# Second attention: mask and maximum of a head pair in one VectorE operation over 1500 keys

**Trace summary.** One profiled execution on the slowest core, in us unless ns is written; L12 is line 12 of the kernel. 1 busy time (PEld: TensorE's weight loads), 2 busy tenths in 40 slices (PEclk: granted clock), 3 DMA queues, 4 the chain that ended last, 5 costly groups with the idle time before them and its releaser, 6 DMA issues. The chain is left out here.

```text
span 3846.0 us, 101294 instructions
## 1 busy us (share of the span) xinstructions
PE 3394.4 (88%) x37472; PEld 1939.6 (50%) x37472; DVE 2110.6 (55%) x4807; ACT 1468.1 (38%) x3126; POOL 1419.5 (37%) x1109
## 2 busy tenths in 40 slices
PE   2699989898989899968489999999999999999977
PEld 1365555555555555646234444444444444444467
DVE  6444434343444444423257776776767677777714
ACT  0133333333333333411035555555555555555510
POOL 0445444354444455200154443344334433444100
PEclk7899999898999999978689999999999999999965
DMA  4466666565656666421333444333433443343242
GB/s 122 110 162 148 141 142 141 131 152 124 157 126 159 141 141 155 93 89 39 90 96 102 105 105 105 88 97 105 104 89 98 105 104 92 101 106 88 67 136 67
DMA packets 346452, 434.79 MB, mean 113 GB/s; under 512 B 209880, under 2 KB 249432, under 8 KB 345944
## 3 DMA queue, kind: packets, MB, share of 16 engines
q1 hardware_dynamic: 254040, 404.10, 42.1%
q10 hardware_dynamic: 91904, 23.87, 2.9%
HBM read 165.97 MB, written 33.03 MB: 52 GB/s over the span
## 5 line engine op out<-in xcount | busy, mean ns | idle before, releaser
L1397 DVE CUSTOM_DVE_ANT_0 a_mx<-a_mx,a_mask_f 128x500 f32<-128x500 f32 x1536 | 1001.9, 709 | 491.0 <-PE a_mx L1419 482.7
L1342 ACT ACTIVATE a_probs<-a_ex 128x448 f32<-128x448 f32 x1536 | 727.2, 546 | 679.6 <-PE a_ex L1436 679.6
L986 DVE TENSOR_REDUCE a_neg_max<-a_mx 128x1 f32<-128x1500 f32 x256 | 440.5, 1721 | 677.7 <-PE a_mx L1009 677.7
L931 ACT ACTIVATE a_probs<-a_ex 128x448 f32<-128x448 f32 x768 | 364.0, 550 | 490.9 <-PE a_ex L1021 490.4
L1436 PE MATMUL a_ex<-a_stack_q,a_stack_k 112*128 112x224 bf16 x3072 | 550.6, 260 | 0.0
L1433 PE MATMUL a_ex<-a_i,a_stack_m 120*128 120x448 bf16 x1536 | 550.1, 358 | 0.1
L1075 PE MATMUL a_pj<-a_ctxt,a_w_sb 128*128 128x512 f32 (+1 forms) x768 | 382.5, 621 | 137.7 <-DVE a_identb L954 69.9
L1459 PE MATMUL a_pv<-a_probs,a_v_sb 128*9 128x224 f32 (+1 forms) x6144 | 489.3, 354 | 0.0
L1266 POOL TENSOR_SCALAR a_mask_f<-a_mask_f 128x1500 f32<-128x1500 f32 x32 | 127.6, 3987 | 904.4 <-DMA a_mask_f<-in_amask 904.2
L1419 PE MATMUL a_mx<-a_stack_k,a_stack_q 48*128 48x500 bf16 x1536 | 424.0, 378 | 35.9 <-DMA a_stack_q<-q_stack 13.3
L1061 PE MATMUL a_pj<-a_w_sb,a_ctxt 128*128 128x256 f32 (+1 forms) x1536 | 403.4, 407 | 21.4 <-issue 12.5
(11 more groups left out here) (142 smaller groups left out, 3832.5 us busy)
## 6 DMA issues: line engine op xcount, KB each, us to landing
a_stack_k<-a_k_parts SPq DMA_DIRECT2D x384, 375.0 KB
a_ctxt<-in_ctx_t SPq DMA_DIRECT2D x64, 1500.0 KB, 6.7
a_stack_k<-a_mask_p SPq DMA_DIRECT2D x128, 328.1 KB
a_stack_k<-a_k_parts SPq DMA_DIRECT2D x768, 46.9 KB
a_mask_f<-in_amask SPq DMA_DIRECT2D x64, 328.1 KB
o_t<-a_ot_sb ACTq DMA_DIRECT2D x128, 112.0 KB, 2.4
l_ot<-o_t SPq DMA_DIRECT2D x4, 3584.0 KB, 14.5
a_kmask<-in_kmask SPq DMA_DIRECT2D x32, 187.5 KB, 6.7
```

The costliest lines, as they stand in the source:

```text
L931: nc.scalar.activation(probs[(3 * ss + j) % NP][:], ex[j][:, 0:COLS], ACT.Exp).then_inc(s_exp, 1)
L986: nc.vector.tensor_reduce(neg_max[w % 2][:, pair:pair + 1], mx[:, :, 0:CH], AX.XY, ALU.max, negate=True).then_inc(s_mxd, 1)
L1342: nc.scalar.activation(probs[(3 * ss + j) % NP][:], ex[j][:, 0:COLS], ACT.Exp).then_inc(s_exp, 1)
L1397: nc.vector.tensor_tensor_reduce(out=mx[c][:, 0:CH], in0=mx[c][:, 0:CH], in1=mask_f[x][:, c * CH:(c + 1) * CH], scale=1.0, scalar=-3.40282 ...
```

**Old kernel.**

- time, median of 3 runs: 3837.39 us (3835.77 to 3853.93)
- profiled execution: 3847.79 us, its span 3846.0 us
- mean granted TensorE clock: 0.928
- busy, share of the span: PE 88%, PEld 50%, VectorE (DVE) 55%, ScalarE (ACT) 38%, GpSimd (POOL) 37%
- 1900 to 2700 us (second attention), 800 us: PE 757.18, DVE 557.14, ACT 396.45, POOL 336.49 us, clock 0.96
- 2700 to 3600 us (second attention), 900 us: PE 888.72, DVE 643.33, ACT 476.72, POOL 362.51 us, clock 0.99

**Computes.**

```python
def _gqa_forward(hidden_state, encoder_hidden_state, encoder_attention_mask, Wq, bq, Wk, bk, Wv, bv, Wo, bo, gamma, beta):
    b, l, _ = hidden_state.shape            # 32, 56
    s = encoder_hidden_state.shape[1]       # 1500
    q = hidden_state @ Wq + bq
    k = encoder_hidden_state @ Wk + bk
    v = encoder_hidden_state @ Wv + bv
    q = q.reshape(b, l, KVH, GROUPS, HD).transpose(0, 2, 3, 1, 4)   # 8 key heads, 4 query heads each, HD = 8
    k = k.reshape(b, s, KVH, HD).transpose(0, 2, 1, 3)
    v = v.reshape(b, s, KVH, HD).transpose(0, 2, 1, 3)
    scores = jnp.einsum('bkgld,bksd->bkgls', q, k) * scale
    scores = scores + encoder_attention_mask[:, :, None, :, :]      # (32, 1, 56, 1500)
    attn = jax.nn.softmax(scores, axis=-1)
    out = jnp.einsum('bkgls,bksd->bkgld', attn, v)
    out = out.transpose(0, 3, 1, 2, 4).reshape(b, l, H)
    out = out @ Wo + bo
    x = out + hidden_state
    ...                                     # layer norm, times gamma, plus beta

x = _L0_xattn_ref(x, ctx_2048, ...)         # cross attention of 16 heads, then an MLP
x = _L1_xattn_ref(x, ctx_2048, mask_Bx1xSxS2_ff0, ...)   # _gqa_forward above
return x
```

**Modification.** One VectorE operation over 1500 keys takes the place of three over 500 in each of the 512 head pairs. The three banks become one tensor. TensorE waits once for a pair, until the whole pair before has been reduced, then issues its three matmuls, and signals once after the third. The maximum of a pair is now one number, so the first small operation of `split_max`, which reduced over the three chunks and negated, becomes a subtraction from zero.

```diff
--- before.py
+++ after.py
@@ -1148,11 +1148,11 @@
         w_sb = sb("w_sb", [128, KT, 2, ly.kvd])
         bkv = sb("bkv", [128, 1])
         ident, identb = sb("ident", [128, 128]), sb("identb", [128, 128], BF16)
-        pair_max = [sb(f"pair_max{i}", [128, 4, NCH]) for i in range(2)]
+        pair_max = [sb(f"pair_max{i}", [128, 4]) for i in range(2)]
         neg_max, neg_rest, zero = sb("neg_max", [128, 4]), sb("neg_rest", [128, 4]), sb("zero", [128, 4])
         neg_parts = [sb(f"neg_parts{i}", [128, 4, 3], BF16) for i in range(2)]
 
-        mx = [pb(f"mx{i}", [128, 512]) for i in range(NCH)]
+        mx = pb("mx", [128, NCH, 512])
         ex = [pb(f"ex{i}", [128, 512]) for i in range(3)]
         pv, pj = pb("pv", [128, 512]), pb("pj", [128, 512])
 
@@ -1242,7 +1242,7 @@
                     if unit_in(i, v + 4):
                         load_stack(i, v + 4)
                     if u == 2 and batch_in(i, b + 2) and not (isinstance(i, int) and PB * i + b + 2 < 2):
-                        wait(sp, s_mxd, SLOTS * UB * (PB * i + b + 1), apart=True)
+                        wait(sp, s_mxd, NSS * UB * (PB * i + b + 1), apart=True)
                         load_mask(PB * i + b + 2, b % 2)
 
             iterations(sp, body)
@@ -1371,8 +1371,8 @@
 
             def split_max(i, w):
                 g, parts = 4 * (UPI * i + w), neg_parts[w % 2]
-                dve.wait_ge(s_mxd, SLOTS * (UPI * i + w + 1))
-                nc.vector.tensor_reduce(neg_max[:], pair_max[w % 2][:], AX.X, ALU.max, negate=True).then_inc(s_nm, 1)
+                dve.wait_ge(s_mxd, NSS * (UPI * i + w + 1))
+                nc.vector.tensor_tensor(neg_max[:], zero[:], pair_max[w % 2][:], ALU.subtract).then_inc(s_nm, 1)
                 dve.wait_ge(s_nm, g + 1)
                 wait(dve, s_mt, UPI * i + w - 1)
                 nc.vector.tensor_tensor(parts[:, :, 0], neg_max[:], zero[:], ALU.add).then_inc(s_nm, 1)
@@ -1392,12 +1392,11 @@
                         x = (w // UB) % 2
                         if pair == 0 and w % UB == 0:
                             wait(dve, s_ms, 4 * (PB * i + w // UB) + 1, apart=True)
-                        for c in range(NCH):
-                            wait(dve, s_mxs, SLOTS * (UPI * i + w) + NCH * pair + c + 1, apart=True)
-                            nc.vector.tensor_tensor_reduce(
-                                out=mx[c][:, 0:CH], in0=mx[c][:, 0:CH], in1=mask_f[x][:, c * CH:(c + 1) * CH],
-                                scale=1.0, scalar=-3.4028235e38, op0=ALU.add, op1=ALU.max,
-                                accum_out=pair_max[w % 2][:, pair, c:c + 1]).then_inc(s_mxd, 1)
+                        wait(dve, s_mxs, NSS * (UPI * i + w) + pair + 1, apart=True)
+                        nc.vector.tensor_tensor_reduce(
+                            out=mx[:, :, 0:CH], in0=mx[:, :, 0:CH], in1=mask_f[x][:].rearrange("p (c k) -> p c k", c=NCH),
+                            scale=1.0, scalar=-3.4028235e38, op0=ALU.add, op1=ALU.max,
+                            accum_out=pair_max[w % 2][:, pair:pair + 1]).then_inc(s_mxd, 1)
                         if pair == 3:
                             split_max(i, w)
 
@@ -1414,11 +1413,11 @@
                 s = w % 4
                 if pair == 0:
                     wait(pe, s_stack[s], STACK * uses(i, w), apart=True)
+                wait(pe, s_mxd, NSS * (UPI * i + w) + pair, apart=True)
                 for c in range(NCH):
-                    wait(pe, s_mxd, SLOTS * (UPI * i + w) + NCH * pair + c - 2, apart=True)
-                    nc.tensor.matmul(mx[c][:, 0:CH], stack_q[s][PROD, 2 * pair:2 * pair + 2, :],
-                                     stack_k[s][PROD, pair // 2, c * CH:(c + 1) * CH],
-                                     start=True, stop=True).then_inc(s_mxs, 1)
+                    mm = nc.tensor.matmul(mx[:, c, 0:CH], stack_q[s][PROD, 2 * pair:2 * pair + 2, :],
+                                          stack_k[s][PROD, pair // 2, c * CH:(c + 1) * CH], start=True, stop=True)
+                mm.then_inc(s_mxs, 1)
 
             def exp_scores(i, v, slot):
                 s, b = v % 4, v // UB
```

**Outcome.** Slower: a run takes 1.2% more time than it did.

The changed kernel takes 3888.14 us (median of 4 runs, 3880.59 to 3910.25) against 3843.47 us for the kernel before (median of 4, 3835.77 to 3853.93). The ratio is 1.0124, 95% interval 1.0072 to 1.0176: slower, by some 45 us. The profiled execution took 3910.25 us, the longest of the four, so its trace shows the loss larger than the median does.

What follows compares the result with a forecast made beforehand. TensorE was taken to set the pace of the second attention. Some 6 us in plain steps and 19 us behind the split made 25 us, from 3838 to 3863 us, range 3842 to 3896.

Steps and rivals of the forecast that it cites:

- TensorE sets the pace: Second attention, plain step: pairs start 2.86 us apart on TensorE; some 0.2 us per pair off VectorE gains nothing.
- The closed loop: TensorE and VectorE through one set of banks: 0.03 us lost in each of six plain steps, some 6 us.
- A held small operation in unit 1: Pair behind `split_max`, with L1378 late beside GpSimd: TensorE waits 0.87 us, 0.6 more, once a batch, 19 us.
- Unit 0 has such a delay too: In unit 0 the split is delayed as well, but the projection hides it; nothing added to the sum.
- The new subtraction might be held like its neighbour: In `split_max`, a risk beside the sum: the new subtraction held up like L1378 adds 20 to 30 us.

**Why the forecast had the direction, half the size, and the wrong main term.**

The changed kernel got slower by 1.24% (1.0072 to 1.0176), 45 us between the medians; the forecast was 3863 us, some 25 us more than before, with a range of 3842 to 3896. The main cause is the first of the five small VectorE operations that split the maxima of a unit (8 heads of one batch, four units to a batch; units are named here by the steps that are running). The change made it a subtraction of two SBUF tensors, where it had been a reduction with one, and GpSimd, which splits masks and keys at that time, now holds it up: the small operation lasts until GpSimd's running operation has ended, and the third and fifth behind it are then held too, so TensorE gets its banks late. With the reduction put back and all else of the change kept, the kernel took 3845.28 us beside 3840.05 for the kernel before. With the subtraction put into the kernel before, and nothing else of the change, it took 3865.23. That the direction came out right is in part luck: the largest term of the forecast's sum was a loss that did not come, and what made the kernel slower stood beside the sum, as a risk.

Point by point:

- **TensorE sets the pace, and a cheaper reduction gains nothing.** Right. In a plain step the maximum scores of two pairs were 2.86 us apart before and 2.87 after, though the reduction of a pair went from three operations, 0.64 us apart, to one of 1.73 us.
- **The closed loop, 2.89 us against 2.86, costs 6 us.** The loop was the time from a pair's first matmul through its reduction back to the next pair's. Its size was right: the trace after has 0.94 us to the reduction, 1.64 to the read of its result, 0.14 for the read and 0.15 to the next matmul, 2.87 in all. (The forecast's own terms for the reduction, 0.64 and 1.04 us, add up to 1.68 and not to the 1.64 that it used, which is what was measured.) It costs nothing in the steady part, as it just fits into the step: with the split made of reductions alone in both kernels, 29 batches took 1556.4 us with one release for the three banks and 1558.1 us with three. The forecast missed its one visible place: at the start of the stage, with nothing but maximum scores for TensorE to do, pairs go 3.31 us apart instead of 1.9. With the reduction put back, the stretch from the first reduction to the first split of the second batch took 72.2 us instead of 66.1.
- **A held small operation in unit 1 now costs 0.6 us more a batch, 19 us.** This is a step that failed, and it was the largest term of the sum. That some 0.4 us of slack goes was true: with the reduction put back, 1.23 us of holds lengthened one unit 1 by 1.19 us, where before 1.37 us had cost 0.97. But the term took the hold itself as given, and it counted a later start (0.22 us of its 0.6) behind an end of the held operation that it kept where it was. The split comes later against GpSimd's work, and with the reduction put back its holds in unit 1 came to 13.5 us over 29 batches instead of 25.8, so that unit 1 lost 10.4 us there and 13.5 in the kernel before. In the changed kernel unit 1 gives back 11.6 us: it is held in 4 batches instead of 29, and takes 351.6 instead of 363.2 us over the 29 batches.
- **Unit 0 has such a delay too, but its projection hides it.** The second step that failed, and the one that counts. True of the holds of before, 2.4 us in the example (1.43 and 1.33 us instead of 0.17 each): unit 0 took 435.3 us over 29 batches with them, and 435.3 with a split of reductions alone, none of them held. It was wrong for the holds of after. Three operations are held there, for 2.50, 1.33 and 2.94 us, and TensorE waits 2.73 us behind them. Unit 0 costs 55.2 us more over 29 batches in the profiled execution.
- **The new subtraction might be held like its neighbour, 20 to 30 us.** The forecast named it as the tail of the range, and it was the outcome. The trace of before had it nearly in full: in 124 splits the reduction in front took 165 to 167 ns each time, and the addition behind it up to 2364 ns. What sets them apart is the number of SBUF inputs, one and two. The kind of operation changed with it in all the runs; but the operation over 1500 keys, which has two inputs and only one of them in SBUF, was never held either, though 127 of its 492 began while a GpSimd operation ran. The forecast took from that trace how long a hold is and not which operations can be held. That made a certain cost into a chance.
- **The clock was left out.** In the profiled execution, six waits in unit 0 have the granted clock at the lower level behind them, as at 2768 to 2772 us, where it was 0.57 in the mean after a wait of 2.73 us. Those six intervals hold 29.2 of the 55.2 us. In the kernel before with the subtraction alone the waits come in up to three pieces, two intervals are so long, and the ratio to the kernel before is 1.0067 (1.0048 to 1.0087) instead of 1.0124. That the undivided wait is what lowers the clock more often fits both traces, but wasn't isolated, and the length of a wait does not decide it by itself: the clock fell behind waits of 1.60 and 1.62 us and stayed up behind 1.80 and 1.88.

The Trainium skill, page "SBUF — State Buffer", section "Who interferes with whom", says that a VectorE instruction with two SBUF inputs contends with a GpSimd instruction that reads SBUF, and that the second one to issue blocks until the first has finished. The traces agree: as a subtraction of two SBUF tensors the first small operation took up to 2833 ns, as a reduction never over 167 ns; each held operation ended within 0.04 us of the end of one of GpSimd's; and five reductions with one SBUF input each left no hold at all.

With no holds in either kernel, what is left of the change is too small to tell from nothing in the whole time: 3828.85 us with the one operation over 1500 keys, 3827.02 us with three over 500, the ratios to the kernel before 0.9981 (0.9961 to 1.0001) and 0.9961 (0.9944 to 0.9978). The holds cost the kernel before 13 us too. That is what they cost and not yet a gain to be had, as the split made of reductions alone leaves out the second and third part of the maximum.

**What to carry to other kernels.**

When a change swaps a small VectorE operation for another kind, count its SBUF inputs, and look whether GpSimd is at work beside it: an operation of 0.17 us can last as long as GpSimd's operation does, 3 us here. Sort the rows of the kernel before into groups that are held and groups that never are (minimum and maximum, not the mean) ahead of pricing the new one. Slack that hides two holds need not hide three, and the wait that is left can bring the clock down behind it.

**What the runs showed of the hardware.**

- In a chain of small VectorE operations beside a chain of GpSimd operations, holds alternate: the operation right behind a held one ran in 0.17 us, and the one after that was held again in 25 of 29 batches. Moving the first hold by one place moved all others, from 1.43 and 1.33 us (second and fourth) to 2.50, 1.33 and 2.94 us (first, third, fifth).
- GpSimd lost no time by it: its subtraction of 1500 columns at line 1271 took 3035 ns in the median before and after.
- The large reduction, with one input in PSUM and one in SBUF, is not held beside a running GpSimd operation: over 492 times it took 1714 to 1729 ns, and 127 of them began while GpSimd was in an operation.
